# ScalarE applies the last mask, the last norm moves to the next window, and GpSimd and TensorE reorder some low parts in a pipelined graph kernel

**Profiler page.** One profiled execution on the slowest core, in us unless ns is written; L12 is line 12 of the kernel. 1 busy time (PEld: TensorE's weight loads), 2 busy tenths in 40 slices (PEclk: granted clock), 3 DMA queues, 4 the chain that ended last, 5 costly groups with the idle time before them and its releaser, 6 DMA issues.

```text
span 620.3 us, 9908 instructions
## 1 busy us (share of the span) xinstructions
PE 589.4 (95%) x2633; PEld 462.3 (75%) x2633; DVE 550.7 (89%) x1177; ACT 399.9 (64%) x764; POOL 435.5 (70%) x347
## 2 busy tenths in 40 slices
PE   7999999999999999999999999999999999999992
PEld 5677888777777777878777777877777777687772
DVE  5986979889999999999999999999999999877677
ACT  4867766767666585776757576675676668555551
POOL 0645554868789696887969687896887779675343
PEclk9999999999999999999999999999999999999997
DMA  7714114346363653736365373735537373210101
GB/s 257 296 35 132 38 36 158 114 151 223 101 228 93 216 156 106 246 116 227 101 202 170 101 239 107 234 114 171 190 109 237 104 221 118 86 51 2 51 1 51
DMA packets 92002, 86.66 MB, mean 140 GB/s; under 512 B 7760, under 2 KB 64080, under 8 KB 91984
## 3 DMA queue, kind: packets, MB, share of 16 engines
q1 hardware_dynamic: 91712, 86.31, 43.0%
q10 hardware_dynamic: 272, 0.13, 0.1%
HBM read 62.56 MB, written 23.86 MB: 139 GB/s over the span
## 4 chain that ended last, share of the span: by engine, by line
POOL 33%; PE 29%; issue 25%; DVE 7%; ACT 2%; DMA 2%; SPq 1%; POOLq 1%; DVEq 0%; ACTq 0%
POOL z_h L714 9%; POOL tok_lo L705 6%; POOL adjt_lo L641 5%; PE ps_tok L1501 4%; POOL tok_lo L698 3%; PE ps_tok L1494 2%; POOL h_lo L653 2%; POOL rstd L663 2%; PE ps_r L1336 2%; POOL cent L667 2%; POOL y_out L677 2%; PE ps_r L1338 2%; POOL rstd L647 2%; PE ps_r L1337 2%; PE ps_z L1338 2%
## 5 line engine op out<-in xcount | busy, mean ns | idle before, releaser
L714 POOL TENSOR_TENSOR z_h<-z_gate,h 128x512 f32<-128x512 f32 x80 | 105.5, 1319 | 19.4 <-ACT z_gate L921 18.9
L653 POOL TENSOR_TENSOR h_lo<-h,h_hi 128x512 fp32r<-128x512 f32 x64 | 84.6, 1322 | 47.2 <-ACT h_hi L741 47.2
L705 POOL TENSOR_TENSOR tok_lo<-rows,tok_hi 128x512 fp32r<-128x512 f32 x48 | 66.7, 1390 | 60.4 <-ACT tok_hi L741 60.3
L837 ACT ACTIVATE ps_in<-ps_in,gru_bias 128x512 f32<-128x512 f32 x80 | 53.0, 662 | 81.4 <-DVE ps_in L1191 81.0
L1501 PE MATMUL ps_tok<-edges,tok_lo 128*128 (+1 forms) x320 | 89.1, 400 | 5.0 <-POOL tok_lo L705 4.8
L1494 PE MATMUL ps_tok<-edges,tok_hi 128*128 (+1 forms) x320 | 88.2, 397 | 1.3 <-ACT tok_hi L741 1.3
L641 POOL TENSOR_TENSOR adjt_lo<-adjt_in,adjt_hi 128x512 fp32r<-128x512 f32 x56 | 77.4, 1404 | 2.3 <-ACT adjt_hi L741 2.3
L1501 PEld LDWEIGHTS ps_tok<-edges,tok_lo 128*128 128x128 f32 x320 | 58.8, 188 | 24.6 <-POOL tok_lo L705 11.3
L1494 PEld LDWEIGHTS ps_tok<-edges,tok_hi 128*128 128x128 f32 x320 | 59.4, 188 | 16.9 <-ACT tok_hi L741 2.1
L1229 DVE SCALAR_TENSOR_TENSOR ps_in<-z_gate,ps_in 128x512 f32<-128x512 f32 x80 | 55.6, 695 | 15.4 <-ACT ps_in L837 12.2
L1315 DVE SCALAR_TENSOR_TENSOR r_hn<-ps_hn,gru_bias,r_gate 128x512 f32<-128x512 f32 x80 | 58.9, 736 | 10.6 <-ACT r_gate L913 9.9
(11 more groups left out here) (177 smaller groups left out, 1575.3 us busy)
## 6 DMA issues: line engine op xcount, KB each, us to landing
adjt_in<-in_adj_t_dram SPq DMA_DIRECT2D x14, 1024.0 KB, 5.5
adj_in<-in_adj_dram SPq DMA_DIRECT2D x14, 1024.0 KB, 7.4
rows<-passage SPq DMA_DIRECT2D x192, 64.0 KB, 2.0
passage<-early_blocks SPq DMA_DIRECT2D x36, 256.0 KB, 2.0
x_in<-in_x_dram SPq DMA_DIRECT2D x16, 256.0 KB, 7.3
xt_in<-in_x_t_dram SPq DMA_DIRECT2D x15, 256.0 KB, 3.0
out_dram<-y_out SPq DMA_DIRECT2D x15, 256.0 KB, 2.3
passage<-last_blocks SPq DMA_DIRECT2D x14, 256.0 KB, 2.2
```

The costliest lines, as they stand in the source:

```text
L653: nc.gpsimd.tensor_tensor(h_lo[new][:], h[new][:], raw(h_hi[new][:]), ALU.subtract).then_inc(s_h_lo, 1)
L705: nc.gpsimd.tensor_tensor(tokens(tok_lo), rows_by_tokens(MOVED[slot + 1]), tokens(raw(tok_hi[:])), ALU.subtract).then_inc(s_tok_lo, 1)
L714: nc.gpsimd.tensor_tensor(z_h[:], z_gate[:], h[own][:], ALU.mult).then_inc(s_zh, 1)
```

**Timings so far.**

| | before |
|---|---|
| median time | 622.19 us |
| profiled execution, its time | 622.07 us |
| profiled execution, its span | 620.3 us |
| TensorE matmul (PE) busy | 589.4 us (95%) |
| VectorE (DVE) busy | 550.7 us (89%) |
| GpSimd (POOL) busy | 435.5 us (70%) |
| ScalarE (ACT) busy | 399.9 us (64%) |
| PE, DVE, POOL, ACT busy in 240 to 280 us | 39.18, 37.31, 32.54, 27.20 us of 40 |
| TensorE clock granted in 240 to 280 us | 1.00 |

**Task.**

```python
# x [16, 512, 128], adj [16, 512, 512], mask [16, 512], all fp32; 5 GRU layers
adj_norm = adj / (sum(adj, -1, keepdims=True) + 1e-8)
h = relu(concat([x, adj_norm @ x], -1) @ W0 + b0)
x1 = layernorm(x + h)
A = (adj != 0)
h = x1
for l in range(5):
    agg = A^T @ (h @ W[l])
    gi, gh = agg @ w_ih.T + b_ih, h @ w_hh.T + b_hh
    r, z = sigmoid(gi_r + gh_r), sigmoid(gi_z + gh_z)
    n = tanh(gi_n + r * gh_n)
    h = (1 - z) * n + z * h
out = layernorm(x1 + h * mask[..., None])
```

**Modification.** The mask is multiplied by ScalarE from last_rows into ps_b[2] (four activations), and VectorE adds the kept x1 in one operation in slot 2; before, VectorE did both in four operations in slot 1. The statistics, the power, the centring and the scaling of that batch are done in the next window: statistics on VectorE in slot 1, the variance in slot 2, and the three GpSimd operations all at the head of slot 2 (before, two of them in slot 3 and the scaling in slot 4). TensorE makes the second half of the neighbour sums after the gate sums of slot 1, with the products that need adjt_lo last, and VectorE's transpose of the result moves behind r_hn of slot 1. GpSimd makes tok_lo of slot 0 between two adjacency low parts, and in slot 4 makes h_lo of the new batch ahead of z_h; ScalarE makes the two copies for it ahead of z_gate. The load of the state of layer 1 is issued ahead of the store of the neighbour sums.

```diff
+    def masks(self):
+
+
+        return 3 <= self.first < self.batches - 1
+
+    def averages(self):
+
+
+        return 4 <= self.first < self.batches
+
+    def averaged(self, each, k):
+
+        return self.value(lambda n: each * (n - 4) + k)
+
...
                     store_state(w, 1)
+                    load_state(w, 1)
                 if w.means():
                     store_blocks(late_blocks, mean_passage, s_nsum_out, w.prepared(1, 1), s_mean_passed)
-                if w.trips():
-                    load_state(w, 1)
-                if w.means():
                     load_rows(mean_rows, mean_passage, s_mean_passed, w.passed(16, 1), s_mean_rows)
                 if w.trips():
...
+                if w.averages():
+                    sp.wait_ge(s_out, w.averaged(1, 1))
+                    sp.dma_start(out[w.batch(4)].rearrange("(c p) d -> p c d", p=P), y_out[:]).then_inc(s_stored, 16)
+                if w.finishes() and not w.masks():
 
                     sp.wait_ge(s_out, w.finished(1, 1))
                     y = x1 if w.first == B + 2 else y_out
                     sp.dma_start(out[w.batch(3)].rearrange("(c p) d -> p c d", p=P), y[:]).then_inc(s_stored, 16)
...
+                def moved_low(slot):
+
+                    pool.wait_ge(s_tok_hi, w.turned(slot + 2))
+                    nc.gpsimd.tensor_tensor(tokens(tok_lo), rows_by_tokens(MOVED[slot + 1]),
+                                            tokens(raw(tok_hi[:])), ALU.subtract).then_inc(s_tok_lo, 1)
+
...
                         if slot == 0 and w.makes_parts():
                             adjt_lo_of(0)
+                            if w.next_moved(slot):
+                                moved_low(slot)
                             adjt_lo_of(1)
                         if slot == 1 and w.makes_parts():
                             adjt_lo_of(2)
                             adjt_lo_of(3)
                         if slot == 4 and w.means():
                             rstd1_of_batch()
-                        if slot == 4 and w.finishes():
-                            last_scale()
                         if slot == 4 and not w.ramps():
 
                             pool.wait_ge(s_x1_hi, w.prepared(1, 1))
                             nc.gpsimd.tensor_tensor(tok_lo[:], x1[:].rearrange("p c d -> p (c d)"),
                                                     raw(tok_hi[:]), ALU.subtract).then_inc(s_x1_lo, 1)
-                    if w.finishes() and (slot == 3 and w.prepares() or slot == 2 and w.idles()):
+                    if slot == 2 and w.averages():
+                        pool.wait_ge(s_stored, w.finished(16, 0))
+                        pool.wait_ge(s_var2, w.averaged(1, 1))
+                        nc.gpsimd.tensor_tensor(rstd2[:], var2[:], minus_half[:], ALU.pow).then_inc(s_rstd2, 1)
+                        centred().then_inc(s_cent2, 1)
+                        pool.wait_ge(s_rstd2, w.averaged(1, 1))
+                        pool.wait_ge(s_cent2, w.averaged(1, 2))
+                        scaled().then_inc(s_out, 1)
+                    if slot == 2 and w.idles():
                         last_norm()
-                    if w.next_moved(slot):
-
-                        pool.wait_ge(s_tok_hi, w.turned(slot + 2))
-                        nc.gpsimd.tensor_tensor(tokens(tok_lo), rows_by_tokens(MOVED[slot + 1]),
-                                                tokens(raw(tok_hi[:])), ALU.subtract).then_inc(s_tok_lo, 1)
+                    if w.next_moved(slot) and slot > 0:
+                        moved_low(slot)
                     if slot == 3 and w.first == 1:
                         rstd1_of_batch()
                     if w.unit_before(slot) and made < LAYERS and not (slot == 4 and w.means()):
                         state_low(slot)
-                    if w.unit(slot):
-
-                        pool.wait_ge(s_z, w.units(slot + 1))
-                        nc.gpsimd.tensor_tensor(z_h[:], z_gate[:], h[own][:], ALU.mult).then_inc(s_zh, 1)
                     if slot == 4 and w.means():
 
                         pool.wait_ge(s_h0_hi, w.prepared(1, 1))
                         pool.wait_ge(s_h0, w.prepared(1, 1))
                         nc.gpsimd.tensor_tensor(h_lo[0][:], h[0][:], raw(h_hi[0][:]),
                                                 ALU.subtract).then_inc(s_h0_lo, 1)
+                    if w.unit(slot):
+
+                        pool.wait_ge(s_z, w.units(slot + 1))
+                        nc.gpsimd.tensor_tensor(z_h[:], z_gate[:], h[own][:], ALU.mult).then_inc(s_zh, 1)
+                    if slot == 4 and w.means():
                         state_low(slot)
...
+                def masked_of_batch():
+
+                    act.wait_ge(s_rows, w.finished(Q * 16, Q * 16))
+                    act.wait_ge(s_nsum_out, w.prepared(1, 1))
+                    b = w.batch(3)
+                    for c in range(C):
+                        last = nc.scalar.activation(ps_b[2][:, c * P:(c + 1) * P].rearrange("p (f j) -> p f j", f=Q),
+                                                    last_rows[:, :, c, :], ACT.Copy,
+                                                    scale=mask_cols[:, bass.ds(b * C + c, 1)])
+                    last.then_inc(s_masked, 1)
+
...
+                    if slot == 2 and w.masks():
+                        masked_of_batch()
...
                     if slot == 4 and w.ramps():
                         x1_hi_of_batch()
+                    if slot == 4 and w.means():
+                        h0_parts_of_batch()
+                        evacuate(h[0][:], ps_b[1][:]).then_inc(s_h0, 1)
                     if w.unit(slot):
                         act.wait_ge(s_z_sum, w.units(slot + 1))
 
                         if w.first > 0 or slot > 0:
                             act.wait_ge(s_h, w.units(slot))
                         nc.scalar.activation(z_gate[:], ps_z[:], ACT.Sigmoid, bias=rz_bias[:, 1:2]).then_inc(s_z, 1)
-                    if slot == 4 and w.prepares():
+                    if slot == 4 and w.ramps():
                         h0_parts_of_batch()
-                    if slot == 4 and w.means():
-                        evacuate(h[0][:], ps_b[1][:]).then_inc(s_h0, 1)
...
+                def masked_pre2():
+
+                    dve.wait_ge(s_masked, w.finished(1, 1))
+                    dve.wait_ge(s_x1_kept, w.finished(1, 1))
+                    dve.wait_ge(s_cent2, w.freed())
+                    nc.vector.tensor_tensor(pre2[:].rearrange("p c d -> p (c d)"), ps_b[2][:],
+                                            x1_kept[:, bass.ds(kept, 1), :, :].rearrange("p o c d -> p (o c d)"),
+                                            ALU.add).then_inc(s_end_read, 1)
+
...
+                def aggregates2():
                     for c in range(C):
                         nc.vector.bn_aggr(mv[:, c, :], stats[:, c, :]).then_inc(s_mv2, 1)
+
+                def variance2():
+                    nc.vector.tensor_scalar(var[:], mv[:, :, 1], LN_EPS, None, ALU.add).then_inc(s_var2, 1)
+
+                def moments2():
+                    aggregates2()
                     dve.wait_ge(s_mv2, w.finished(C, C))
-                    nc.vector.tensor_scalar(var[:], mv[:, :, 1], LN_EPS, None, ALU.add).then_inc(s_var2, 1)
+                    variance2()
 
...
-                        if slot == 2 and not w.ramps() and w.finishes():
-                            stats2_of_batch()
...
+                    if slot == 2 and w.means():
+                        row_inverse(w.prepared(1, 1))
+                    if slot == 2 and w.averages():
+                        dve.wait_ge(s_mv2, w.averaged(C, C))
+                        variance2()
+                    if slot == 2 and w.means():
+                        dve.wait_ge(s_rinv, w.prepared(2, 1))
+                        nc.vector.reciprocal(row_inv[:], row_eps[:]).then_inc(s_rinv, 1)
...
+                    if slot == 1 and w.averages():
+                        dve.wait_ge(s_end_read, w.averaged(1, 1))
+                        stats2_of(range(C))
+                    if slot == 2 and w.masks():
+                        masked_pre2()
+                    if slot == (2 if w.averages() else 1) and w.finishes() and not w.masks() and not w.idles():
                         pre2_of_batch()
-                        if slot == w.end_slot() and not w.prepares():
+                        if slot == w.end_slot() and not w.averages():
                             stats2_of_batch()
-                    if w.prepares() and slot == 1:
+                    if w.prepares() and slot == 1 and not w.means():
                         row_inverse(w.prepared(1, 1))
-                    if w.finishes() and slot == 2 and w.prepares():
-                        moments2()
...
-                        if slot == 1:
+                        if slot == 1 and not w.means():
                             dve.wait_ge(s_rinv, w.prepared(2, 1))
```

(85 more changed lines are left out.)

**Outcome.** Change in run time: -2.4%.

The changed kernel takes 607.21 us (median of four runs; lowest 605.41, highest 608.06) against 622.29 us for the kernel before in the same comparison: ratio 0.9761, 95% interval 0.9731 to 0.9792, 15 us faster. The profiled execution has a span of 603.6 us against 620.3 us.

What follows compares the result with a forecast made beforehand. TensorE was taken to set the pace, busy 39 of 40 us, with VectorE at 37. Half a microsecond gained in each of 12 windows, 6 us, and nothing at the ends: 622 - 6 = 616 us, 80% range 607 to 626.

Steps and rivals of the forecast that it cites:

- Three waits for low parts: TensorE's weight loads wait for GpSimd's h_lo, tok_lo and adjt_lo: 0.53, 0.49 and 0.60 us per window, all addressed.
- Only half a microsecond per window is kept: Of 1.62 us per window, 0.5 us stays gained: VectorE, nearly full, is relieved by 0.4 us; TensorE waits for agg_lo.
- GpSimd's slot 2 gets three operations in front of its tok_lo: Three operations, 3.1 us, fill 1.47 us of idle time; this tok_lo comes about 1.5 us later, roughly its slack.
- ScalarE's four mask operations: The mask on ScalarE, about 1 us by estimate, delays the tok_hi of slot 2.
- The ends cost a microsecond or two at most: Outside the steady windows nothing is gained; a later last norm costs at most a microsecond or two.
- The way to the slow side: tok_lo of slots 3 and 4 late by 1 us or more; TensorE loses 2.2 us per window, 629 us; slower: 0.21.

**Why the prediction was wrong.**

Forecast were 616 us (607 to 626); measured were 607.21 us, at the range's fast end. The direction was right, and the gain was 15 us instead of 6.

**The main cause.** Before, VectorE's last residual was four small operations that each read two SBUF tensors, and an operation that met a busy GpSimd came through only when a GpSimd operation ended. That befell three of the four in six windows, two in three windows and none in three: the set took 3.09 us on average per window, the five slots that the kernel repeats, and up to 4.13 us. This made agg_lo late, the low part of the aggregate that VectorE makes, and TensorE waited 12.2 us for it. With that residual alone turned into one operation the kernel took 0.9862 of its time (adding the bank of the neighbour sums and leaving out the masked last state) or 0.9851 (still reading two SBUF tensors, the mask left out), that is 8.5 to 9 us of the 15. With the new orders of GpSimd, ScalarE, TensorE and the loads on top of the residual from the bank the ratio was 0.9798. The later norm is the rest to 0.9761; the two times do not tell them apart, but a window is 0.43 us shorter with it, 35.04 us against 35.47 us. What the orders give alone, with the four operations left as they were in slot 1, was not run. The parts need each other: taken back one at a time from the changed kernel, the mask's move costs 43 us (the four operations then stand in slot 2), TensorE's order 18 us and GpSimd's order 12 us, 73 us together where the whole change is worth 15.

**Three waits for low parts, 1.62 us per window, all addressed: right.** TensorE's waits for GpSimd's low parts tok_lo, h_lo and adjt_lo fell from 11.3, 6.9 and 2.2 us in the whole execution to 2.2 us, none and 0.5 us. With GpSimd's order alone put back the first two stood at 16.6 us together again.

**Only half a microsecond per window is kept, since VectorE is relieved by 0.4 us and TensorE will wait for agg_lo instead: the step that failed.** The prediction took the four operations of the residual at 1.10 us, from one window, and that was one of three in twelve in which GpSimd happened to be idle; their replacement took 0.65 us, about the 0.68 us forecast. The relief was 3.09 - 0.65 = 2.4 us per window. So VectorE kept up with the faster TensorE, the wait for agg_lo fell from 12.2 to 5.8 us where the prediction had it growing, and a window gained 1.65 us, not 0.5 us. The page of the kernel before had the true size: 56 of these operations, 14 sets of four, were busy for 39.4 us, which is 2.8 us for a set. Their durations in the kernel before (ns, least/median/most) show why one window misleads:

```profile
L1147 DVE SCALAR_TENSOR_TENSOR pre<-last_rows,mask_cols,x_kept x56: 309/348/1459, 123.4 to 593.4; 128x128 f32<-128x128 f32 x56
```

**GpSimd's slot 2 gets three operations in front of its tok_lo, about the slack it has: right.** They took 3.1 us and filled it, and in the 12 windows one wait for that tok_lo came of it, 0.35 us long. ScalarE's four mask operations took 1.24 us, where the prediction had 1 us.

**The ends cost a microsecond or two at most: too low.** The end got 3.35 us longer, the start 1.9 us shorter. In the first window of the drain the residual is still the four operations, now in slot 2; the timeline of VectorE in the changed kernel:

```profile
546.35 3.02 DVE L1191 SCALAR_TENSOR_TENSOR pre<-last_rows,mask_cols,x_kept 128x128 f32<-128x128 f32 x4
...
550.80 0.69 DVE L993 TENSOR_TENSOR tok_lo<-ps_tok,tok_hi 128x512 fp32r<-128x512 f32 x1
```

and of TensorE's weight loads:

```profile
551.54 0.76 PEld L1576 LDWEIGHTS ps_tok<-edges,tok_hi 128*128 128x128 f32 x4 [3.17 <-DVE tok_lo L993]
```

The set, 3.02 us where it takes 1.1 us beside an idle GpSimd, stands ahead of tok_lo in VectorE's queue, and so do the statistics behind it, until 550.89 us; TensorE waits 3.17 us for that tok_lo. In the kernel before TensorE has no such wait in the drain for a tok_lo.

**The way to the slow side, tok_lo of slots 3 and 4 late behind the norm and the loads: it did not come.** All waits of TensorE for GpSimd's tok_lo are 2.2 us in the whole execution.

**What to carry to other kernels.**

Take the length of an operation from its group's mean and spread over all windows, not from the one window that happens to be on the screen; a least of 309 ns and a most of 1459 ns for the same shape is itself the finding, and the median, 348 ns, hides it. Where GpSimd runs most of the time, several small VectorE operations with two SBUF operands are dear, as each can wait for GpSimd anew (four cost 8.5 to 9 us more than one here): make them one, or let one operand come from PSUM. Before an operation is given a new slot in a full in-order queue, look at what stands behind it there: against one operation, the set of four cost some 9 us in slot 1 of the kernel before, and 43 us in slot 2 of the changed one, right ahead of r_hn, for which TensorE then waited 2.3 us per window.

**What the runs showed of the hardware.**

A VectorE operation of 128x128 with both inputs in SBUF took 309 ns at the least and up to 1459 ns while GpSimd was working, and the slow ones ended about 0.15 us after a GpSimd operation did. With one input in PSUM, 128x512 took 0.65 us in all 12 windows of the changed kernel, with GpSimd at work beside it in every one. The Trainium skill states such a contention in "SBUF — State Buffer", section "Who interferes with whom": "A DVE instruction with two SBUF inputs contends with a GpSimd instruction that reads SBUF", while one with at most one SBUF input, outside the two-port modes, does not. The traces agree, for the operation of 128x512 that reads two SBUF tensors (0.65 us in three windows, 1.56 to 1.67 us in nine) and for the one that reads the bank (0.65 us).

The wait is paid once per instruction, not by the byte: one operation of 128x512 waited once and took 1.58 us, where four of 128x128 on the same data waited up to four times, for 4.12 to 4.46 us.

It met tiny operations as well, which have one tensor input: the variance and row_eps, 128x4, took 0.16 to 0.17 us when GpSimd was idle, and up to about 1.0 and 1.26 us beside it. The same section of the Trainium skill names tensor_scalar among the operations that can enter a two-port mode and so can take the shared ports; the lengths here agree with that, but in which mode they ran no trace here shows.

GpSimd pays too, it seems: its low part of 128x512 takes 1.29 us, and 1.74 us where VectorE was making the edges from SBUF, as at 255.95 us in the changed kernel.
